# Linear attention and routed experts on one core: batches pipelined in stage A, routing shared between two engines, expert weights loaded later

## The chip, the cores and the metric

The kernel runs on one core of one Trainium2 chip. The metric is the device time of one launch in microseconds. TensorE appears in the profile as PE (matmuls) and PEld (weight loads), VectorE as DVE, ScalarE as ACT, GpSimd as POOL and the queue of SyncE, which issues most DMAs, as SPq.

## The reference

The input x is 16 batches of 512 tokens with 128 channels. Both branches read the normalised xn, and their sum is added to x.

```python
xn = _layernorm(x)
# attention
q, k, v = silu(xn @ Wq), silu(xn @ Wk), xn @ Wv          # 16 heads of 8
q, k = _lrpe(q, theta), _lrpe(k, theta)                  # cat(t*cos(pos*theta), t*sin(pos*theta))
out = ((q @ k.T) * tril) @ v                             # no softmax
out = (out @ Wo) * sigmoid(xn @ G1 @ G2)
out = layernorm(out) * gamma + beta
# experts: 3 of 12 for each token, weights by softmax of the 3 logits
y = sum over chosen e of w_e * (gelu(xn @ Wup[e] + bup[e]) @ Wdown[e] + bdown[e])
return x + out + y
```

## The kernel before

The work is cut into tiles of 128 tokens, called t, 64 in all; a batch b has four (chunks c = 0 to 3). Each engine has its own program, written out by hand, and semaphores order them. There are three stages.

**Stage A** goes over the 16 batches. SP loads x into a ring of four (`load_x`, L271). VectorE takes mean and variance (`statistics_and_choice`, L780: `bn_stats`, `bn_aggr`, then `shift` and `rstd` and the semaphore `mv_ready`); GpSimd raises to the power -0.5 (L412) and multiplies (L421); ScalarE normalises into `big` (L668); TensorE transposes (`transpose_rows`, L487), ScalarE copies the transposed batch out (`copy_T`, L675), TensorE multiplies by the router's weights (`router`, L494), ScalarE copies the logits (L680), and VectorE picks the best experts (`max`, `max_index`, two copies into `top_logit` and `top_expert`). VectorE does statistics of batch b+4 and choices of batch b in one call, with three `drain` instructions in it. After the first four statistics it works out all angles of the rotation in one run (L818 to L834).

**Between A and B** (the prologue of attention): TensorE projects the first three chunks (`project`, L513, and `values_gates`, L518), VectorE turns the choices into one-hot tables (`pick`, L859), TensorE counts them with matmuls against a triangle and against ones (`count_picks`, L544), VectorE reads the counts (`read_counts`, L866) and computes where each token's row goes: running sums (`expert_bases`, L873), `token_slots` (L886, L887), `pad_slots`, and `choice_slots(k)` for each of the three choices (L890 to L892). `tile_experts` (L912 to L919) finds which expert each of the 108 expert tiles uses.

**Stage B** is the attention, chunk by chunk. TensorE does the energies of the next chunk (L528), transposes, the projection three chunks ahead, the output with state (L574) and energy (L579), the state (L586). VectorE masks the energies (`mask_energy`, L941), which the next energies and the output wait for, and gates (`gate_out`, L948). The values go to DRAM (`keep_v`, L286) and come back in another layout (`load_vmask`, L292), all in order on SP. In batch 0, `route(c)` puts the rest of the routing between VectorE's chunks, and after batch 0 SP loads the weights of the first six expert tiles (`load_expert`, L340). Meanwhile GpSimd scatters each row of `big` to its three places in DRAM (192 indirect DMAs, L443).

**Stage C** goes over 108 expert tiles of 256 rows, six to a round: load the rows (L357, after all scatters), transpose (L618), copy (`copy_xT`, L1059), up (L628), gelu (L760), down (L639), bias and weight (`add_bias`, L1065, L1070), scatter of the results (L456). A tile's rows may be loaded only when the results of the tile six before it are stored. Before round 0, VectorE computes the variance of the attention's outputs (`out_moments`) and GpSimd takes its power (L412 again, `out_rstd`), which `finish` in the rounds needs. At the end the results are read back and added.

## Time and profile before

| what | us |
|---|---|
| median of 3 runs | 861.95 (860.84 to 862.71) |
| the profiled execution | 860.98 |
| its span, first to last instruction | 859.1 |
| stage A, up to the last logits | 61.8 |
| prologue, up to the second masked chunk | to 91.4 |
| stage B ends, first transposes of stage C | 391.3 |
| last matmul of stage C | 805.7 |

The span lies 1.9 us under the time of its own execution, which lies 1.0 us under the median. The profile's times count from the start of the span. A wait in brackets at the end of a row is the idle time of that engine just before the instruction, and what ended it.

### The profile page before, as it was taken

To read this page: it belongs to the slowest core of one execution; us is meant where nothing else is said; L and a number is where in the kernel's file an instruction comes from. 1 tells how busy PE (TensorE), PEld (TensorE's weight loads), DVE (VectorE), ACT (ScalarE), POOL (GpSimd) and SP (SyncE) were. 2 spreads that over 40 slices of the span, in tenths; PEclk is the share of its full clock that TensorE was granted. 3 is DMA by queue.
4 is the path that set the end of the run, shared out by engine and by line. 5 is a ranking of instruction groups with operands and counts; after the bars stand their busy time and mean duration, and the time that the engine had idled before them with its cause. 6 is when DMAs were issued, how large, how long until landed. Compare 5 with 4: busy or idle time off the path is not lost.

```text
span 859.1 us, 30549 instructions
## 1 busy us (share of the span) xinstructions
PE 754.4 (88%) x10982; PEld 696.8 (81%) x10982; DVE 482.1 (56%) x1422; ACT 373.7 (43%) x969; POOL 472.3 (55%) x568
## 2 busy tenths in 40 slices
PE   4793869999999999996999999999999999999500
PEld 4782868988889989995999999999999999999400
DVE  7886936666666666662344444444444444443186
ACT  4673425545455545542444444444444444444200
POOL 3320577777767777305556566666566656655400
PEclk9998879999999999997999999999999999999855
DMA  6431473333333333212577777877777777776299
GB/s 200 151 121 28 140 238 91 96 89 93 98 86 88 97 95 96 74 37 75 196 238 230 246 233 245 247 241 235 241 248 245 237 240 245 240 226 201 81 379 353
DMA packets 151426, 151.20 MB, mean 176 GB/s; under 512 B 50640, under 2 KB 128352, under 8 KB 151392
## 3 DMA queue, kind: packets, MB, share of 16 engines
q1 hardware_dynamic: 137760, 121.69, 47.2%
q0 software_dynamic: 13632, 29.09, 9.6%
q8 instruction: 17, 0.28, 0.1%
q14 instruction: 17, 0.14, 0.0%
HBM read 109.07 MB, written 41.65 MB: 175 GB/s over the span
## 4 chain that ended last, share of the span: by engine, by line
PE 51%; DMA 17%; SPq 15%; issue 7%; DVE 6%; ACT 2%; POOL 1%; DVEq 0%; POOLq 0%; ACTq 0%
PE bank L639 22%; DMA kept_v<-v_sb 11%; PE e_banks L628 11%; PE bank L628 11%; SPq L292 10%; DMA big<-y_rows 4%; PE e_banks L618 3%; SPq L282 2%; PE bank L513 1%; PE e_banks L528 1%; DVE stat L787 1%; DVE gate_all L1101 1%; SPq L286 1%; ACT big L668 1%; PE bank L579 1%
## 5 line engine op out<-in xcount | busy, mean ns | idle before, releaser
L456 POOL DMA_INDIRECT y_rows<-route_buf x216 | 210.1, 973 | 68.5 <-issue 65.9
L443 POOL DMA_INDIRECT rows_sorted<-big,pos_slot x192 | 188.2, 980 | 61.5 <-issue 60.7
L639 PEld LDWEIGHTS bank<-ring_w_all,energy_sb 128*128 128x128 f32 x1728 | 211.1, 193 | 5.5
L639 PE MATMUL bank<-ring_w_all,energy_sb 128*128 128x128 f32 x1728 | 211.3, 276 | 0.0
L1065 DVE TENSOR_TENSOR route_buf<-bank,ring_w_all 128x256 f32<-128x256 f32 x108 | 45.9, 425 | 216.2 <-PE bank L639 216.2
L760 ACT ACTIVATE energy_sb<-e_banks,ring_w_all 128x256 f32<-128x256 f32 x216 | 90.4, 470 | 119.7 <-PE e_banks L628 118.5
L760 ACT ACTIVATE energy_sb<-bank,ring_w_all 128x256 f32<-128x256 f32 x216 | 90.3, 470 | 111.2 <-PE bank L628 110.0
L941 DVE TENSOR_TENSOR energy_sb<-e_banks,cst 128x640 f32<-128x640 f32 x128 | 99.6, 819 | 52.4 <-PE e_banks L528 52.4
L628 PE MATMUL e_banks<-silu,ring_w_all 128*128 128x256 f32 x432 | 105.6, 389 | 5.0 <-issue 3.4
L628 PE MATMUL bank<-silu,ring_w_all 128*128 128x256 f32 x432 | 102.3, 380 | 0.0
L628 PEld LDWEIGHTS e_banks<-silu,ring_w_all 128*128 128x128 f32 x432 | 80.1, 196 | 14.6 <-issue 5.5
L454 POOL TENSOR_TENSOR turn<-cst 128x1 f32 (+1 forms) x108 | 34.3, 317 | 93.2 <-DVE route_buf L1070 93.1
L628 PEld LDWEIGHTS bank<-silu,ring_w_all 128*128 128x128 f32 x432 | 78.0, 191 | 8.3
L528 PE MATMUL e_banks<-roped,km 32*64 32x64 f32 (+3 forms) x4096 | 71.9, 252 | 10.3 <-DVE energy_sb L941 8.2
L528 PEld LDWEIGHTS e_banks<-roped,km 32*64 32x64 f32 x4096 | 63.0, 132 | 19.7 <-DVE energy_sb L941 8.3
L513 PE MATMUL bank<-xt,wqk 128*128 128x128 f32 x512 | 73.0, 288 | 3.6 <-ACT silu L702 3.6
L513 PEld LDWEIGHTS bank<-xt,wqk 128*128 128x128 f32 x512 | 65.5, 200 | 5.5 <-ACT silu L702 4.9
L709 ACT ACTIVATE km<-roped,cst 128x256 f32<-128x256 f32 x128 | 58.1, 505 | 0.5 <-DVE roped L960 0.5
L1070 DVE TENSOR_SCALAR route_buf<-route_buf 128x128 f32<-128x128 f32 x216 | 52.3, 284 | 3.8
L579 PE MATMUL bank<-energy_sb,vmask 128*32 128x128 f32 (+3 forms) x2048 | 51.6, 242 | 0.6 <-DMA vmask<-kept_v 0.6
L579 PEld LDWEIGHTS bank<-energy_sb,vmask 128*32 128x32 f32 x2048 | 49.7, 140 | 2.7 <-DMA vmask<-kept_v 0.8
L1059 DVE COPY silu<-e_banks 128x256 f32<-128x256 f32 x108 | 45.1, 418 | 11.5 <-POOL out_rstd L412 10.0
(116 smaller groups left out, 883.0 us busy)
## 6 DMA issues: line engine op xcount, KB each, us to landing
ring_w_all<-experts SPq DMA_DIRECT2D x108, 578.0 KB, 3.8
route_buf<-rows_sorted SPq DMA_DIRECT2D x108, 130.0 KB, 3.0
big<-y_rows SPq DMA_DIRECT2D x16, 768.0 KB, 8.2
energy_sb<-x SPq DMA_DIRECT2D x16, 256.0 KB, 3.2
kept_T<-ring_w_all SPq DMA_DIRECT2D x16, 256.0 KB, 2.1
xt<-kept_T SPq DMA_DIRECT2D x64, 64.0 KB
kept_v<-v_sb SPq DMA_DIRECT2D x64, 64.0 KB
vmask<-kept_v SPq DMA_DIRECT2D x256, 16.0 KB
```

The costliest lines, as they stand in the source:

```text
L292: sp.dma_start(vmask[c][KW * r:KW * (r + 1), :, KW * r:KW * (r + 1)], at(kept_v, CH * b + c)[:, KW * r:KW * (r + 1)].rearrange("(j m) w -> ...
L443: pool.indirect_dma_start(rows_sorted, bass.IndirectOffsetOnAxis(pos_slot[:, k, t:t + 1], 0), big_rows[:, t, :], None).then_inc(scattered, 16)
L456: pool.indirect_dma_start(y_rows, bass.IndirectOffsetOnAxis(ring_x[j][:, c, D:D + 1].bitcast(U32), 0), ring_y[j][:, c, :], None).then_inc( ...
L513: mm = pe.matmul(QK_BANK[:, i * P:(i + 1) * P], wqk[:, i, :], xt[c][:], start=True, stop=True)
L528: mm = pe.matmul(bank[g][64 * a:64 * a + 64, span(j)], km[c % 2][rows, a, j, :, :].rearrange("p x m -> p (x m)"), roped[c][rows, 2 * a, KW ...
L579: mm = pe.matmul(O_BANK[32 * g:32 * g + 32, KW * j:P], vmask[c][:, j, g:D:G], energy_of(c % 2)[:, g, span(j)], start=(c == 0 and j == 0), ...
L628: mm = pe.matmul(bank[2 + 2 * (j % 2) + f // 2][:, (f % 2) * MT:(f % 2 + 1) * MT], ring_w[j][:, f * P:(f + 1) * P], xT[j % 2], start=True, ...
L639: mm = pe.matmul(bank[6 + j % 2][:, c * D:(c + 1) * D], hid[j % 2][:, f, c * P:(c + 1) * P], ring_w[j][:, W_DOWN + f * D:W_DOWN + (f + 1) ...
L709: op = act.activation(km[c % 2][:, :, :, x, :], roped[c][:, 1:4:2, :].rearrange("p a (j m) -> p a j m", m=KW), ACT.Copy, scale=const("pair ...
L760: op = act.activation(hid[j % 2][:, f, :], bank[2 + 2 * (j % 2) + f // 2][:, (f % 2) * MT:(f % 2 + 1) * MT], ACT.Gelu, bias=ring_w[j][:, W ...
L941: dve.tensor_tensor(energy_of(c)[:, g:g + 2, :], e_banks[:, g:g + 2, 0:BLOCKS], const("causal").unsqueeze(1).broadcast_to([P, 2, BLOCKS]), ...
L1070: op = dve.tensor_scalar(ring_y[j][:, c, :], ring_y[j][:, c, :], ring_x[j][:, c, D + 1:ROW], None, ALU.mult)
```

## The change

- Stage A: VectorE's call becomes `group(i)`, which works on several batches, each at another step, so that no step needs a result of the same group; the drains go. The tables `top8` and `top8_at` cover all tiles, so that the two copies go, and the one-hot table is written for each batch. The angles are done one step in each group. x has a ring of six in another buffer.
- Chunks 0 to 2 of batch 0 are projected, and the first half of the counts taken, inside stage A, with the ScalarE, VectorE and SP work that belongs to them.
- The first energies come ahead of the second half of the counts; VectorE masks chunk 0 ahead of the routing; the twelve running sums become one scan over a table turned to (expert, tile) order.
- The product with the one-hot table and its sum over experts go to GpSimd (`choice_places`), for each choice just ahead of its 64 scatters; so does the sum for the pads.
- `tile_experts` goes to the last batch of stage B. Two experts' weights are loaded behind it, then four tiles of rows, then four more experts.
- TensorE transposes the first rows of stage C ahead of the last output projection; `finish` runs in rounds 1 to 16 instead of 0 to 15. Table loads of ScalarE are written by hand.

```diff
@@ sync
+                sp.dma_start(xin[b % X_RING], x_t[b]).then_inc(x_loaded[b % X_RING], 16)
...
+                if b == 12:
+                    sp.wait_ge(xnT_kept[1], 16)
+                    keep_v(0, 0)
+                    load_xt(1, 0)
...
             stage_b(0)
-            sp.wait_ge(slots_ready, K + 2)
-            for j in range(RING):
-                load_expert(0, j)
...
             stage_b(B - 1)
+            sp.wait_ge(tiles_ready, 1)
+            for j in range(2):
+                load_expert(0, j)
             sp.wait_ge(scattered, 16 * (PT + K * NT))
...
             for j in range(ROWS_AHEAD):
                 load_rows(0, j)
+            for j in range(2, RING):
+                load_expert(0, j)
             sp.wait_ge(gated_ready, NT)
@@ gpsimd
+            def sum_experts(out, a):
+                for n in (E // 2, E // 4):
+                    then(pool.tensor_tensor(a[:, :, 0:n], a[:, :, 0:n], a[:, :, n:2 * n], ALU.add))
+                then(pool.tensor_tensor(out, a[:, :, 0], a[:, :, 1], ALU.add))
+                then(pool.tensor_tensor(out, out, a[:, :, 2], ALU.add))
...
+            def choice_places(k):
+                then(pool.tensor_tensor(eq2.rearrange("p (t e) -> p t e", e=E), slot, onehot[k], ALU.mult))
+                sum_experts(place[:], eq2.rearrange("p (t e) -> p t e", e=E))
+                pool.tensor_copy(pos_slot[:, k, :], place[:]).then_inc(place_ready, 1)
...
             for k in range(K):
-                pool.wait_ge(slots_ready, k + 2)
+                choice_places(k)
+                pool.wait_ge(place_ready, k + 1)
                 pool.wait_ge(scattered, 16 * (PT + NT * k))
@@ tensor
+                if b in (7, 9, 12):
+                    project(0, (7, 9, 12).index(b))
+                    values_gates(0, (7, 9, 12).index(b))
+                if b == 13:
+                    pe.wait_ge(count_w_ready, 1)
+                    count_picks(0)
+            pe.wait_ge(logits_ready, B)
+            energy(0, 0)
+            count_picks(1)
...
             rows_T(0, 0)
             rows_T(0, 1)
+            out_proj(NT - 1, CH - 1)
             up(0, 0)
@@ scalar, after copy_logits(b)
+                if b == 8:
+                    act.wait_ge(angles_ready, 1)
+                    for a in range(2):
+                        op = act.activation(rot[:, a, :], rot[:, a, :], ACT.Sin)
+                    op.then_inc(rot_ready, 1)
+                    silus(0, 0)
+                    copy_vg(0, 0)
+                if b == 11:
+                    silus(0, 1)
+                    copy_vg(0, 1)
+                if b == 12:
+                    mask_keys(0, 0)
+                if b == 13:
+                    silus(0, 2)
+                if b == 14:
+                    mask_keys(0, 1)
+                    read_counts(0, 0)
+                    read_counts(1, 0)
@@ vector
+            for i in range(B + CHOICE_LAG + 2):
+                group(i)
...
+                if i < 11:
+                    angles(i)
+                if i == 14:
+                    dve.wait_ge(rot_ready, 1)
+                if i in (14, 16, 18):
+                    rope(0, (i - 14) // 2)
             def attention():
-                rope(0, 0)
-                rope(0, 1)
-                for i in range(4):
-                    read_counts(i)
-                rope(0, 2)
+                choice_gaps()
+                mask_energy(0, 0)
+                expert_bases()
+                pad_bases()
+                token_slots()
                 choice_weights()
-                expert_bases()
-                token_slots()
-                mask_energy(0, 0)
-                pad_slots()
-                choice_slots(0)
...
-                        if known(b, 0):
-                            route(c)
+                        if last and c in (1, 2):
+                            tile_experts(c - 1)
                 rounds(dve, 0, B, stage_b)
+                copy_xT(0, 0)
+                copy_xT(0, 1)
                 gate_out(NT - 1)
```

`group(i)` holds, in this order: shift and rstd of batch i-2, `bn_aggr` of i-1, `bn_stats` of i, `max_index` of i-6, the one-hot table of i-7, `max` of i-5, and waits only for results of earlier groups.

## Rows read from the trace of the kernel before

**Rows 1.** The cores view: span and mean granted TensorE clock.
```profile
core 0: 859.1 us, clock 0.951
```

**Rows 2.** The page's 40 slices of 21.5 us: busy tenths of TensorE, granted clock.
```profile
PE   4793869999999999996999999999999999999500
...
PEclk9998879999999999997999999999999999999855
```

**Rows 3.** The timeline of stage A: start, us, engine, line, operation, count.
```profile
11.74 0.87 DVE L818 TENSOR_SCALAR rot<-cst,theta_sb 128x512 f32<-128x512 f32 x2
...
20.66 0.69 DVE L834 TENSOR_SCALAR rot<-rot 128x1024 f32<-128x1024 f32 x1
...
43.36 0.72 PEld L487 LDWEIGHTS e_banks<-cst,big 128*128 128x128 f32 x4 [0.33 <-ACT big L668]
...
43.91 0.87 DVE L787 BATCH_NORM_STATS2 stat<-energy_sb 128x6 f32<-128x128 f32 x4
44.06 1.83 PEld L494 LDWEIGHTS e_banks<-wcat,ring_w_all 128*128 128x128 f32 x8
...
46.47 0.17 DVE L805 COPY top_logit<-top 128x12 f32<-128x12 f32 x1
...
46.63 0.90 DVE L787 BATCH_NORM_STATS2 stat<-energy_sb 128x6 f32<-128x128 f32 x4
```

**Rows 4.** The groups by line, 0 to 70 us: busy, mean ns, idle before.
```profile
L412 POOL TENSOR_TENSOR rstd<-rstd,cst 128x4 f32<-128x4 f32 x16 | 16.1, 1009 | 26.8 <-DVE rstd L799 26.7
...
L421 POOL TENSOR_TENSOR shift<-shift,rstd 128x4 f32<-128x4 f32 x16 | 3.6, 227 | 1.3
```

**Rows 5.** The timeline: the same eight projection matmuls in two places.
```profile
67.92 2.08 PE L513 MATMUL bank<-xt,wqk 128*128 128x128 f32 x8 [3.58 <-ACT silu L702]
...
92.95 1.06 PE L513 MATMUL bank<-xt,wqk 128*128 128x128 f32 x8
```

**Rows 6.** The timeline of the prologue, from the last logits to the second mask.
```profile
61.62 0.20 ACT L680 COPY logits<-e_banks 128x48 f32<-128x48 f32 x1 [1.51 <-PE e_banks L494]
...
77.08 0.35 DVE L925 TENSOR_REDUCE best<-choice_w 128x64 f32<-128x192 f32 x1
...
78.44 2.30 DVE L873 TENSOR_TENSOR_SCAN route_buf<-route_buf,per_expert 128x64 f32<-128x64 f32 x12
...
82.24 0.94 DVE L886 TENSOR_TENSOR route_buf<-route_buf 128x756 f32<-128x756 f32 x1
...
84.21 1.56 DVE L941 TENSOR_TENSOR energy_sb<-e_banks,cst 128x640 f32<-128x640 f32 x2
...
89.81 1.55 DVE L941 TENSOR_TENSOR energy_sb<-e_banks,cst 128x640 f32<-128x640 f32 x2
```

**Rows 7.** The timeline of stage B: the expert loads, the wait, masks of chunks 8, 63.
```profile
107.80 3.71 SPq L340 DMA_DIRECT2D ring_w_all<-experts  x4
...
123.52 0.87 PE L574 MATMUL bank<-roped,state_sb 128*32 128x128 f32 x12 [6.48 <-DMA vmask<-kept_v]
...
133.58 1.56 DVE L941 TENSOR_TENSOR energy_sb<-e_banks,cst 128x640 f32<-128x640 f32 x2 [0.77 <-PE e_banks L528]
...
384.45 1.56 DVE L941 TENSOR_TENSOR energy_sb<-e_banks,cst 128x640 f32<-128x640 f32 x2 [0.64 <-PE e_banks L528]
```

**Rows 8.** The timeline: routing on VectorE, GpSimd ahead of its scatters, the last scatter.
```profile
87.73 0.95 DVE L890 TENSOR_TENSOR route_buf<-route_buf,picks 128x768 f32<-128x768 f32 x1
...
99.58 0.45 POOL L437 TENSOR_SCALAR big<-cst 128x64 int32<-128x64 f32 x1 [4.67 <-DMA rows_sorted<-big,pad_slot]
...
353.43 0.96 POOL L443 DMA_INDIRECT rows_sorted<-big,pos_slot  x1 [0.31 <-issue]
```

**Rows 9.** The timeline between stages B and C.
```profile
391.27 1.11 PE L618 MATMUL e_banks<-cst,route_buf 128*128 128x128 f32 x4 [0.38 <-DVE gate_all L948]
...
393.53 10.56 POOL L412 TENSOR_TENSOR out_rstd<-out_rstd,cst 128x64 f32<-128x64 f32 x1 [39.14 <-DVE out_rstd L1034]
...
404.12 0.43 DVE L1059 COPY silu<-e_banks 128x256 f32<-128x256 f32 x1 [10.02 <-POOL out_rstd L412]
```

More of the change, by code:

```diff
@@ L206, in build @@
         per_expert = sb("per_expert", [P, 9, E])
+        place = sb("place", [P, NT])
+        pad_terms = sb("pad_terms", [P, PT, E])
+        pad_at = sb("pad_at", [P, PT])
         pos_slot = sb("pos_slot", [P, K, NT], U32)
@@ L808, in _ @@
-            for b in range(4):
-                statistics_and_choice(b, None)
-            dve.wait_ge(consts_loaded, 16)
-            dve.wait_ge(theta_loaded, 16)
-            for i, name in enumerate(("before", "ones")):
-                op = dve.tensor_copy(count_w[:, i, :], const(name))
-            op.then_inc(count_w_ready, 1)
-            for a in range(2):
-                ang = dve.tensor_scalar(rot[:, a, :], const("pos"), theta_sb[:, a:a + 1], None, ALU.mult)
-            then(ang)
+                        op = dve.max(top8[:, CH * b + c, :], logits[b % 3][:, c, :])
@@ L844, in over_tiles @@
                 return ap.unsqueeze(1).broadcast_to([P, NT, E])
-            onehot = [picks[:, k, :].rearrange("p (t e) -> p t e", e=E) for k in range(K)]
-            total, tiles, end, first, base, zero, before, pads_before, full = (per_expert[:, i, :] for i in range(9))
-            whole = base.bitcast(I32)
-            pad_terms = eq.rearrange("p t e -> p (t e)")[:, 0:PT * E].rearrange("p (t e) -> p t e", e=E)
-            pad_at = best[:, 0:PT]
+            zero = per_expert[:, 6, :]
+            whole = before.bitcast(I32)
@@ new lines, in token_slots, with pad_bases @@
+                then(dve.tensor_tensor(slot[:, 1:, :], slot[:, 1:, :], upto_et[:, :, :NT - 1].rearrange("p e t -> p t e"),
+                                       ALU.add))
+                dve.tensor_tensor(slot, slot, over_tiles(base), ALU.add).then_inc(slot_ready, 1)
+            def pad_bases():
+                total = upto_et[:, :, NT - 1]
+                then(dve.tensor_copy(whole, total))
+                then(dve.tensor_scalar(whole, whole, PR.bit_length() - 1, None, ALU.logical_shift_right))
+                then(dve.tensor_copy(full, whole))
@@ new lines, in tile_experts @@
+            def tile_experts(part):
+                if part == 0:
+                    dve.wait_ge(place_ready, K)
+                    then(dve.tensor_copy(ended[:, 0:E], end[0:1, :]))
+                w = SLOT_TILES // 2
+                s0 = part * w
+                grid = end_grid[:, 0:w * E].rearrange("p (s e) -> p s e", e=E)
+                then(dve.tensor_tensor(grid, const("slot")[0:1, s0:s0 + w].unsqueeze(2).broadcast_to([1, w, E]),
+                                       ended[:, 0:E].unsqueeze(1).broadcast_to([1, w, E]), ALU.is_ge))
+                then(dve.tensor_reduce(ended[:, E + s0:E + s0 + w], grid, AX.X, ALU.add))
+                if part == 1:
+                    dve.tensor_scalar(tile_expert[:], ended[:, E:E + SLOT_TILES], float(E - 1), None, ALU.min
+                                      ).then_inc(tiles_ready, 1)
```

391 lines of the change are left out of this document (204 added, 187 removed).

## The prediction

> **What bounds the kernel now.** I read the cores view first [rows 1], then the slices [rows 2], and from there the timeline where TensorE is not full. TensorE is full from about 130 us to the end of stage B and through stage C; the holes are the head (0 to 130 us), the step from B to C at 390 us, and the DMA tail after 805 us, which the change leaves alone. So the change can win in the head and at the step, and nowhere else.
>
> In stage A one batch takes 2.72 us, from one batch's statistics to the next [rows 3]. Two engines are near that. VectorE fills it: statistics at 43.91 us, the copies that close the batch at 46.47, the next batch right behind. TensorE needs 0.72 us for the transposes' weights and 1.83 for the router's, 2.55 together. These are slow matmuls: eight projections of the same form took 2.08 us at 67.92 us and 1.06 at 92.95 [rows 5]. The slices print a granted clock of 9 tenths for stage A [rows 2], but the durations are those of the lower of the two levels, 1.2 GHz, though TensorE was nearly always busy. I go by the durations.
>
> After the last logits at 61.82 us the work is serial. Logits, one-hot tables, counts, running sums, slots, first mask: the mask of chunk 1 starts at 89.81 [rows 6]. Then chunk 8 is masked only at 133.58, 43.8 us for seven chunks, where the 55 chunks from there to the last at 384.45 take 250.9, or 4.56 each [rows 7]. The surplus, 43.8 - 7 x 4.56 = 11.9 us, is VectorE's routing between chunks and the wait of 6.48 us for masked values, which stand on SP's queue behind six expert loads begun at 107.80.
>
> **Stage A, part by part.** VectorE: without the drains (three gaps of about 0.07 us) and with one table of 144 elements in place of two copies, a group is about 2.5 us by the same rows, so VectorE wins 0.2 us a batch at most. The angles filled 11.74 to 21.35 us in one run [rows 3], 9.6 us, in which no statistics ran; the same eleven steps now lie in groups 0 to 10. They still have to be done. VectorE waits for the constants until about 6.6 us (GpSimd and TensorE do now); groups 1 to 9 then hold 9 x 1.4 us of statistics, 4.7 of choices (from group 5 on) and 8.4 of the angles, which gives batch 8's moments at 32.3; with GpSimd's 1.24 [rows 4] and ScalarE's normalise batch 8 is there at about 35.4 us. From there TensorE decides. It has eight transposes (0.72 each) and nine routers (1.83) left, and gets three projections (2.08, and with the values about 2.9 each at this level) and half the counts (1.05): 5.8 + 16.5 + 8.7 + 1.0, with 0.2 us between batches, 33.5 us. Stage A's last router so ends at about 69 to 70 us, where the last logits now come at 61.8: **stage A gets longer by 8 to 9 us**, since work that stood behind it is put on an engine that was nearly full. The waits that come with it: TensorE's projection waits for ScalarE's silu of the one before, with the next transposes behind it; ScalarE's silu waits for the projection, with the next normalise behind it; VectorE's `max` waits for logits, with the next batch's `mv_ready` behind it. Each has about a batch of lead, so I cost them at nothing while the period is TensorE's; without the lead each projection costs up to its own 2.9 us. ScalarE's extra, two sines, three silus and the copies, is about 7 us in eight batches beside 2.4 a batch; still under TensorE. On SP the early `keep_v` and `load_xt` stand behind waits of their own batch, so nothing queues that is due. The ring of six covers a load time that is not late now: nothing.
>
> First rule against this: the Trainium skill, "TensorE: Matmul & The Clock Gate", section "What's actually happening", says that activity releases a throttle which is the default. By that, denser work would lift stage A to the upper level. Rows 3 and 5 show a stage A that was busy and stayed low, so my sum stays low; the other outcome is the second rival.
>
> **Prologue.** What is left behind the last logits (70.4 us): three groups' remains (1.8), the gaps (0.4), the mask of chunk 0 (1.56, its energies are ready), then VectorE alone: one read of counts (0.5), one scan, about eleven small steps, the slots, the weights. Twelve scans of 64 took 2.30 [rows 6]; one of 768 is at most that and, with one start in place of twelve, I take 1.4. Seven small steps lie between 80.74 and 82.24, 0.21 each: 2.5 with the pads' table. The slots take 82.24 to 84.21, 2.0; the weights 77.08 to 78.44, 1.4 [rows 6]. 70.4 + 1.8 + 0.4 + 1.5 + 0.5 + 1.4 + 2.5 + 2.0 + 1.4 = 81.9 for the mask of chunk 1, against 89.8: 7.9 us earlier, although stage A ended later. Its routing after that is GpSimd's, so chunk 2's mask follows its energies at 85.3 instead of 94.5.
>
> **First chunks.** No routing on VectorE and no expert loads on SP: six chunks of 4.56 from 85.3, with 1.5 for TensorE's low level after its wait, put chunk 8 at 114.1 instead of 133.6: **19.5 us**. Stage B then runs at TensorE's pace as before and keeps it.
>
> **GpSimd's part.** `choice_places` is a product of 768 elements and a sum over experts, 1536 element results in five steps, and a cast. The trace has no such step on GpSimd. VectorE took 0.95 for the product [rows 8], which would give 2.5 with its small steps: the lower end. On GpSimd a product of 4 took 0.23 [rows 4] and a step of 64 took 0.45 [rows 8], 3.7 ns an element: about 7 us. The far end is the power, 4 elements in 1.01 [rows 4] and 64 in 10.56 [rows 9], 0.16 us an element, 250 us. I take 7, since products and one-input steps are nearest. Then the pads' scatters start at 83 and end at 89 us, the first choice's 64 scatters start near 96 instead of 100, and two more of 7 us in the chain bring the last from 353.4 to about 363. Stage C needs it 3 us ahead of its first transposes, at 391.3 - 20 - 3 = 368: hidden by 5 us. Without that cover every microsecond of `choice_places` counts three times.
>
> Second rule against it: the Trainium skill, "GPSIMD Engine Reference", section "Engine selection", says not to put two-input elementwise work on GpSimd, about twice as slow as VectorE. From its 4497 ns for 2048 elements a choice would be an estimated 4 us with its starts, and the sum would be the same, since the step is hidden either way; no row of before shows the pair of engines on one step.
>
> **Step from B to C.** `tile_experts` (about 3.8 us on VectorE) now lies in the last two chunks with little to cover it: the last gate comes 1.5 us later. Behind SP's wait for it stand two expert loads, then the rows, so that the first transposes come, in the old frame, at about 395 instead of 391.27. Against that, `copy_xT` of tile 2 no longer stands behind a `finish` that waited 10.02 us for GpSimd's power [rows 9]; tile 2's up matmuls start at about 404.9 by their own chain, where they now start behind that wait at 404.6 and at the low level, so that tile 3 would be 2.6 us earlier. But the power itself starts later, near 399.6, because the last projection stands behind the rows; GpSimd's first result scatters wait for it (10.56), tile 6's rows wait for those, and tile 6 gives about 2.5 us back. Sum: nothing, between 6 lost and 3 won.
>
> **Rivals.**
> 1. *Stage A lifts to the upper level.* Dense projections do what routers did not. Then TensorE's 33.5 us are about 17 and ScalarE becomes the bound at about 64 us, 6 earlier: 836. For: the clock had risen by 92.95 us after dense work [rows 5]. Against: the routers between, which ran 30 us at the low level.
> 2. *Late weights.* Two loads and the rows queue on the same rings, the next four behind them; the six took until the wait ended at 123.52, some 15 us, beside scatters [rows 7]. The step then loses 6: 848.
> 3. *GpSimd's routing becomes the bound, and the kernel slower.* With a cost c per choice the last scatter lands at about 342 + 3c; it delays stage C from c = 9 and eats the whole gain from c = 16. At 20 us a choice: 862 + 12 = 874. For: GpSimd's power took 0.16 us an element [rows 9]. Against: plain steps in rows 4 and 8. Between 9 and 16 us it would be 845 to 862.
> 4. *It doesn't do what it says*: the projections in stage A stall TensorE and ScalarE on each other in turn, so stage A grows by three times 2.9 more: 851.
>
> **How the numbers follow.** The profiled execution took 860.98; 19.5 off the head and nothing at the step leave 841.5, and 1.0 more for the median's distance, about 842. Chances: forecast 0.52 (837 to 846), rival 1 0.20, rival 2 0.12, rival 3 0.06 slower and 0.04 in between, rival 4 0.06. Range 833 to 851: the forecast, rivals 1, 2 and 4. About 0.2% (1.7 us) is what a measurement here can tell from no change: faster 0.92, the same 0.02, slower 0.06.
>
> **What would show it.** In the new profile: the last logits at 69 to 71 us with router loads of 1.83 (rival 1: about 64 us, loads of 0.9); mask of chunk 1 near 82 and of chunk 8 near 114; no wait for masked values in the first two batches; `choice_places` about 7 us on GpSimd and the last scatter before 368; the last energies' mask near 365; the first transposes of stage C some 17 us earlier, up matmuls of tile 2 without the 10 us wait. The forecast is wrong if chunk 8 comes after 122 us, if GpSimd's scatters end after the last mask, or if stage C's first round shows waits of more than 6 us for weights or rows.

## The result and the profile after

The changed kernel, called after below, took **836.96 us** (median of 4 runs, 835.1 to 838.61) beside 862.32 of the kernel before: ratio 0.972 (its time over that of the kernel before, run beside it), 95% interval 0.9692 to 0.9748. The forecast was 842.0, its range 833 to 851. The profiled execution took 838.22 us; its rows below answer to [rows 1] and [rows 2] (cores, then slices of 20.9 us: TensorE's busy tenths and its granted clock).

```profile
core 0: 836.4 us, clock 0.946
```

```profile
PE   2897999999999999959999999999999999999400
PEclk9966999999999999979999999999999999999855
```

TensorE is full from the fifth slice (84 us) on, where it had holes up to 130 us [rows 2]; the 18th still has one, the step from stage B to C. The granted clock has a dent in slices 3 and 4.

Stage A, selected rows from the timeline of TensorE and ScalarE (start, us, engine, line; L549 are a batch's router, L558 a projection with eight matmuls, L590 half of the counts, L743 a batch's logits):

```profile
34.05 1.83 PEld L549 LDWEIGHTS e_banks<-wcat,ring_w_all 128*128 128x128 f32 x8
39.37 2.05 PE L558 MATMUL bank<-xt,wqk 128*128 128x128 f32 x8
44.29 0.97 PEld L549 LDWEIGHTS e_banks<-wcat,ring_w_all 128*128 128x128 f32 x8
45.89 1.35 PE L558 MATMUL bank<-xt,wqk 128*128 128x128 f32 x8 [0.54 <-ACT silu L758]
48.54 1.83 PEld L549 LDWEIGHTS e_banks<-wcat,ring_w_all 128*128 128x128 f32 x8
60.35 2.08 PE L590 MATMUL bank<-picks,count_w 128*128 128x384 bf16 x6
62.86 2.31 PEld L549 LDWEIGHTS e_banks<-wcat,ring_w_all 128*128 128x128 f32 x16
66.28 0.25 ACT L743 COPY logits<-e_banks 128x48 f32<-128x48 f32 x1
```

The same router takes 1.83 us, then 0.97, then 1.83 again, and the last two together 2.31. TensorE came to its upper level behind the first projection and behind the counts. It fell back during the second projection, which took 1.35 us; behind the second and the third (55.23, 2.05 us) the routers took 1.83 again. The last logits come at 66.28 us (61.62 in [rows 6], forecast 70.4).

VectorE's prologue and first masks (timeline):

```profile
68.26 1.55 DVE L1018 TENSOR_TENSOR energy_sb<-e_banks,cst 128x640 f32<-128x640 f32 x2
70.27 0.80 DVE L952 COPY route_buf<-bank 128x384 f32<-128x384 f32 x1 [0.44 <-PE bank L590]
71.10 1.76 DVE L957 TENSOR_TENSOR_SCAN route_buf<-route_buf 128x768 f32<-128x768 f32 x1
...
75.32 1.51 DVE L968 TENSOR_TENSOR route_buf<-route_buf 128x756 f32<-128x756 f32 x1
...
78.99 1.54 DVE L1018 TENSOR_TENSOR energy_sb<-e_banks,cst 128x640 f32<-128x640 f32 x2
82.46 1.55 DVE L1018 TENSOR_TENSOR energy_sb<-e_banks,cst 128x640 f32<-128x640 f32 x2 [0.80 <-PE e_banks L573]
...
111.15 1.55 DVE L1018 TENSOR_TENSOR energy_sb<-e_banks,cst 128x640 f32<-128x640 f32 x2 [0.84 <-PE e_banks L573]
...
361.98 1.55 DVE L1018 TENSOR_TENSOR energy_sb<-e_banks,cst 128x640 f32<-128x640 f32 x2
```

Chunk 0 is masked at 68.26, chunk 1 at 78.99 (89.81 in [rows 6]), chunk 8 at 111.15 and chunk 63 at 361.98 (133.58 and 384.45 in [rows 7]): 22.4 us won by chunk 8 and not one more behind it. Stage A gives back 4.7 of them (last logits at 66.28, not 61.62), the way from there to the mask of chunk 1 wins 15.5 (12.7 us in the place of 28.2), and chunks 1 to 8 win 11.6 (32.2 in the place of 43.8).

GpSimd's tables for the first choice, with VectorE's rotation beside them, and the last scatter (timeline):

```profile
84.93 2.45 DVE L1037 TENSOR_TENSOR roped<-silu,rot 128x512 f32<-128x512 f32 x1 [0.71 <-ACT silu L758]
85.17 1.66 POOL L471 TENSOR_TENSOR route_buf<-route_buf,picks 128x768 f32<-128x768 f32 x1
86.90 1.96 POOL L459 TENSOR_TENSOR route_buf<-route_buf 128x384 f32<-128x384 f32 x2
...
90.08 0.76 POOL L492 TENSOR_SCALAR big<-cst 128x64 int32<-128x64 f32 x1
...
350.19 0.96 POOL L498 DMA_INDIRECT rows_sorted<-big,pos_slot  x1 [0.30 <-issue]
```

From 85.17 to 90.08 a choice took 4.9 us (forecast 7), and the last scatter came at 350.19 (353.43 in [rows 8], forecast 363).

The step from stage B to C (timeline):

```profile
366.86 1.50 SPq L357 DMA_DIRECT2D ring_w_all<-experts  x2
368.41 1.97 SPq L373 DMA_DIRECT2D route_buf<-rows_sorted  x4
371.12 3.65 SPq L357 DMA_DIRECT2D ring_w_all<-experts  x4
373.87 1.14 PE L675 MATMUL e_banks<-cst,route_buf 128*128 128x128 f32 x4 [6.37 <-DMA route_buf<-rows_sorted]
378.07 10.56 POOL L431 TENSOR_TENSOR out_rstd<-out_rstd,cst 128x64 f32<-128x64 f32 x1 [26.92 <-DVE out_rstd L1120]
...
394.81 0.44 PE L675 MATMUL e_banks<-cst,route_buf 128*128 128x128 f32 x2 [1.46 <-DMA route_buf<-rows_sorted]
```

The first transposes come at 373.87, 17.4 us earlier than before (391.27), so 5.1 of the 22.4 are lost here, to rows that stand on SP behind its wait for the experts' table (written at 365.33) and two expert loads; the loads themselves are 1.55 us of it (366.86 to 368.41). Stage C gets 5.5 back. The table cuts the span of every kernel of this study into the same stretches, each from its profile (masks of chunks 8 and 63, first transposes of stage C, end of the last matmul, end of the span):

| kernel | to chunk 8 | 8 to 63 | 63 to first transposes | to last matmul | tail | span |
|---|---|---|---|---|---|---|
| before | 133.58 | 250.87 | 6.82 | 414.39 | 53.4 | 859.1 |
| **after** | 111.15 | 250.83 | 11.89 | 408.90 | 53.6 | 836.4 |
| projections behind | 108.80 | 254.35 | 12.43 | 409.81 | 53.7 | 839.1 |
| drains | 115.34 | 256.18 | 12.31 | 409.37 | 53.6 | 846.8 |
| places on VectorE | 115.12 | 253.95 | 11.91 | 412.34 | 53.8 | 847.1 |
| dense stage A | 108.31 | 253.29 | 11.78 | 409.84 | 53.6 | 836.8 |
| 12 more on GpSimd | 110.92 | 250.78 | 61.61 | 410.06 | 53.5 | 886.9 |
| finish from 0 | 109.75 | 255.39 | 12.12 | 415.58 | 53.8 | 846.6 |
| rows first | 109.45 | 254.60 | 6.39 | 410.20 | 53.7 | 834.3 |
| experts spread | 110.95 | 252.62 | 7.54 | 409.52 | 53.3 | 833.9 |
| keep first | 111.44 | 252.15 | 12.03 | 412.91 | 53.7 | 842.2 |
| loads cut | 116.15 | 363.13 | 13.70 | 409.93 | 53.4 | 956.3 |
| angles and ring | 115.46 | 260.10 | 12.04 | 410.81 | 53.8 | 852.2 |
| all three edits | 107.96 | 251.24 | 5.36 | 409.16 | 53.3 | 827.0 |

"Finish from 0" and "rows first" run the same program as after up to the last masks. In these three the first two columns, 109.45 to 111.15 and 250.8 to 255.4, say how far one execution differs from another: a few us here are no effect of an edit. The last logits differ as well, 64.44 to 67.04 us in seven profiles of kernels with the same stage A, and so does the column to the last matmul, 408.90 (after's) to 412.91 in nine kernels with the same stage C.

### The profile page after: what moved, and what is told of

Its sections match the earlier page's. It is cut to its first block, busy times and chain, and to the rows that moved or that the text cites. A ratio compares the mean times of both kernels' runs of the same rounds, so it can differ in the third digit from the quotient of the medians.

```text
span 836.4 us, 30480 instructions
## 1 busy us (share of the span) xinstructions
PE 748.8 (90%) x10982; PEld 691.1 (83%) x10982; DVE 468.6 (56%) x1375; ACT 374.1 (45%) x971; POOL 491.1 (59%) x595
## 4 chain that ended last, share of the span: by engine, by line
PE 81%; DMA 8%; DVE 6%; POOL 3%; issue 1%; ACT 1%; SPq 1%; POOLq 0%; DVEq 0%; ACTq 0%
PE bank L696 21%; PE bank L685 10%; PE e_banks L685 10%; PE e_banks L573 8%; PE bank L558 7%; PE bank L644 5%; DMA big<-y_rows 4%; PE bank L563 4%; PE bank L651 3%; PE bank L639 3%; PE e_banks L675 3%; PE bank L627 2%; PE bank L581 2%; DMA route_buf<-rows_sorted 2%; PE e_banks L549 1%; POOL out_rstd L431 1%
## 5 line engine op out<-in xcount | busy, mean ns | idle before, releaser
L685 PE MATMUL e_banks<-silu,ring_w_all 128*128 128x256 f32 x432 | 103.5, 383 | 0.0
L573 PEld LDWEIGHTS e_banks<-roped,km 32*64 32x64 f32 x4096 | 63.5, 133 | 14.7 <-DVE energy_sb L1018 2.6
L558 PE MATMUL bank<-xt,wqk 128*128 128x128 f32 x512 | 73.2, 288 | 0.5 <-ACT silu L758 0.5
L558 PEld LDWEIGHTS bank<-xt,wqk 128*128 128x128 f32 x512 | 65.7, 201 | 1.2 <-ACT silu L758 0.6
L1037 DVE TENSOR_TENSOR roped<-silu,rot 128x512 f32<-128x512 f32 x64 | 47.4, 741 | 7.6 <-ACT silu L758 5.3
```

What stands on the lines that cost most here:

```text
L558: mm = pe.matmul(QK_BANK[:, i * P:(i + 1) * P], wqk[:, i, :], xt[c][:], start=True, stop=True)
L573: mm = pe.matmul(bank[g][64 * a:64 * a + 64, span(j)], km[c % 2][rows, a, j, :, :].rearrange("p x m -> p (x m)"), roped[c][rows, 2 * a, KW ...
L685: mm = pe.matmul(bank[2 + 2 * (j % 2) + f // 2][:, (f % 2) * MT:(f % 2 + 1) * MT], ring_w[j][:, f * P:(f + 1) * P], xT[j % 2], start=True, ...
L1037: dve.tensor_tensor(roped[c][:].rearrange("p (a i) s -> p a i s", a=2), silu[:].rearrange("p (a i) s -> p a i s", a=2), rot[:, :, c * P:(c ...
```

## Experiments: stage A

**Projections back behind stage A** (with half of the counts):

```diff
-                if b in (7, 9, 12):
-                    project(0, (7, 9, 12).index(b))
-                    values_gates(0, (7, 9, 12).index(b))
...
+            for c in range(LAG):
+                project(0, c)
+                values_gates(0, c)
+            pe.wait_ge(count_w_ready, 1)
+            count_picks(0)
```

> The three first projections, their ScalarE, VectorE and SP work and the first half of the counts stand behind stage A again; all else is as in the changed kernel. My theory: in stage A they cost TensorE their own time, about 9.5 us at or near the low level, and save more than that behind it. Then the last logits come at 57 to 60 us instead of 66.3, the chain projection, silu, rope, projection takes some 12 us behind them, the mask of chunk 1 starts at about 84 instead of 79.0 and the time is about 5 us over the changed kernel's, near 842. Rival (they only change place): the mask of chunk 1 at 79 and the time within 1 us of 837. Rival (they are most of the gain): the mask at 90 and the time near 849.

838.27 us (837.47 to 841.29), ratio 0.9718 (0.9701 to 0.9734): the same as with the projections inside. The last logits come at 56.80 us and the mask of chunk 1 at 74.90, 4.1 earlier than after and 9 earlier than the theory had it. This part of the change brings nothing: inside stage A the projections even cost the head 4.1 us at chunk 1 and 2.4 at chunk 8, and the time doesn't show it.

**One dense matmul of 512 columns ahead of each of 13 routers**, its result unused:

```diff
+                if b < 13:
+                    pe.matmul(S_BANK, const("ident"), xnT_st[b % 4], start=True, stop=True)
```

> One more matmul of 512 columns (unit matrix against the transposed batch, its result read by nobody) ahead of the router of batches 0 to 12, so TensorE does more in stage A; the rest is the changed kernel. If stage A's slow matmuls are due to what the routers leave TensorE to do, the denser work lifts the level: the weight loads of four routers take about 0.95 us instead of 1.83, the added matmul about 1.05, and the last logits come at 62 to 66 us, the time 1 to 4 us under 837 or the same. If the level stays, each added matmul costs about 2.1 us: the last logits at 85 to 93 us and the time 20 to 27 us over 837.

Stage A's last logits came at 61.68 us, 4.6 earlier with 13 matmuls more; 838.55 us (836.38 to 841.42), ratio 0.9726 (0.9697 to 0.9756). The router of one batch (timeline), then the stretch 48 to 56 us in the windows view of this kernel, of after and of the projections behind (busy us of PE, PEld, DVE, ACT, POOL with counts, then granted clock, DMA share, GB/s):

```profile
48.65 0.19 PEld L551 LDWEIGHTS e_banks<-wcat,ring_w_all 128*128 128x128 f32 x1 [0.24 <-issue]
49.08 0.86 PEld L551 LDWEIGHTS e_banks<-wcat,ring_w_all 128*128 128x128 f32 x7 [0.24 <-issue]
```

```profile
48.00:56.00 8.00, 7.75 (x51) 6.10 (x50) 6.53 (x61) 7.55 (x24) 3.62 (x6) 1.00 0.33 117
```

```profile
48.00:56.00 8.00, 8.00 (x40) 8.00 (x39) 6.40 (x59) 7.63 (x24) 3.62 (x6) 0.50 0.33 116
```

```profile
48.00:56.00 8.00, 8.00 (x41) 8.00 (x40) 4.43 (x49) 5.14 (x14) 1.55 (x3) 1.00 0.35 131
```

With the dense matmul the eight router loads take 0.19 + 0.86 = 1.05 us in the place of 1.83, in every batch with such a matmul from 28 us on. That is rival 1's mechanism, made on purpose: denser work lifts the level. The Trainium skill, "TensorE: Matmul & The Clock Gate", section "What's actually happening", says that activity releases a throttle which is the default; the trace agrees (1.05 against 1.83). The granted clock is printed as 1.00 in the third kernel, whose routers took 1.83 there, as 0.50 in after, whose routers took the same 1.83, and as 1.00 here. In these traces it stands at 1.00 until the first change that the trace records, whatever the durations, and agrees with them from there on: in after 1.00 from 30 to 42 us (routers 1.83), 1.00 from 43.5 to 46.5 (0.97), 0.50 from 47 to 63.5 (1.83). Ahead of that change the durations of a known form tell the level. And 4.6 us of head are not 4.6 us of time: 2.8 are left at chunk 8, and stage B took 2.5 more, within what one execution differs from another.

**The three drains of a group back on VectorE:**

```diff
                     for c in range(CH):
                         op = dve.bn_aggr(mv[b % 2][:, c, :], stat[b % 2][:, c, :])
                     op.then_inc(mv_done, 1)
+                dve.drain()
...
+                dve.drain()
...
+                dve.drain()
```

> Three drains on VectorE in each group of stage A, as many as before the change; nothing else differs from the changed kernel. My theory: VectorE decides the pace only up to batch 8, so the drains cost at most 3 x 0.07 us in some nine groups: the last logits at 66.3 to 68.3, the time 0 to 2 us over 837. Rival (the drains were what bound stage A): 16 groups lengthened by 0.2 us and more, and the waits behind them, the time 4 us or more over 837.

844.72 us (843.07 to 848.62), ratio 0.9789 (0.9771 to 0.9807): 7.8 slower than after, where the theory allowed 2. The last logits are 2.5 later, chunk 8 is 4.2, and stage B, where no drain stands, takes 5.4 more, 0.8 of it beyond the spread. The waits view of TensorE, 108 to 362 us, says what for (us in total, times, longest):

```profile
PE bank L639 <- DMA vmask<-kept_v: 3.2, 5, 1.1
PE bank L644 <- DMA vmask<-kept_v: 1.1, 1, 1.1
```

The same view of after has no row. What ties these waits to the drains isn't shown. Stage B's trip of the values through DRAM is the subject of the last experiments.

**Angles in one run and a ring of four again:**

```diff
-X_RING = 6
+X_RING = 4
...
-                if i < 11:
-                    angles(i)
+                if i == 4:
+                    for a in range(11):
+                        angles(a)
```

> Two parts of the change undone: the angles run again in one piece on VectorE, behind the group of batch 4, and the x ring has four buffers again. Theory (both only move work, TensorE at its low level sets the end of stage A from the ninth batch on, and a wait for x is not what is late): the last logits within 1 us of 66.28, 836 to 839 us. Rival (spreading the angles is what lets TensorE have its batches early: one run of 9.6 us leaves TensorE without transposes, and its level falls): the last logits 4 to 8 us later, and 840 to 845 us.

855.94 us (852.9 to 857.87) beside 869.16 (865.75 to 872.57) of the kernel before: ratio 0.9855 (0.982 to 0.9889). This kernel and the last three of the study ran where the kernel before took 0.8% longer than beside the others, so they are compared by ratio: 0.9855 against 0.972, 0.0135 of the time before, some 11.6 us, worse than after. VectorE's waits up to 67 us, and TensorE's up to 70 us:

```profile
DVE stat L879 <- DMA ring_w_all<-x: 16.9, 8, 4.3
```

```profile
PE e_banks L542 <- ACT big L731: 18.0, 9, 9.8
```

After's rows are 3.3 us in one wait for x, and 6.7 in six waits, longest 3.9, for normalised batches. With the angles in one run TensorE stood still for 9.8 us at 18 to 28 us, and with four buffers x is late eight times. The last logits come at 70.44, 4.2 later, as the rival had it; chunk 8 is 4.3 later and stage B takes 260.1. The kernel before has both parts too, and there VectorE waits for x only twice, 5.2 us in all, the last time at 6.83; six of the eight waits here come from 33.7 us on, long behind the angles. In `group(i)` a batch's `rstd` comes two groups behind its statistics, so x is held longer. These rows suggest that the new order is what needs six buffers, but the two parts weren't tried one by one.

## Experiments: the routing on GpSimd

**The first choice's tables, and the next two, back on VectorE, in batch 0:**

```diff
-                choice_places(k)
...
+                        if known(b, 0) and c < 2:
+                            choice_slots(c + 1)
```

> The product and the sum that give each choice its places are VectorE's again, the first ahead of the mask of chunk 1 and the others behind chunks 0 and 1 of the attention; GpSimd only scatters. My theory: each is about 2.1 us on VectorE, the first wholly on the path (mask of chunk 1 at 81.1 instead of 79.0), the others partly (chunks 1 to 3 take 0.5 to 2 us longer each): the time 3 to 5 us over 837; the last scatter comes some 12 us earlier, which changes nothing. Rival (TensorE's low level hides VectorE there): no more than 1 us over 837.

845.57 us (842.7 to 848.95), ratio 0.9794 (0.9768 to 0.9821), 8.6 slower, where 3 to 5 were expected. Chunk 1 is masked 2.9 later, chunk 2 4.1, chunk 8 4.0; the last scatter comes at 345.37, 4.8 earlier (12 expected), where nobody needs it earlier. So moving the tables is worth about 4 us of head; the rest, 3.1 in stage B and 3.4 in stage C, is not tied to the edit by a row.

**Twelve more products of 768 elements for each choice on GpSimd:**

```diff
+                for _ in range(12):
+                    then(pool.tensor_tensor(eq2.rearrange("p (t e) -> p t e", e=E), slot, onehot[k], ALU.mult))
```

> Twelve more products of 768 elements on GpSimd for each of the three choices' tables (their result is thrown away). A product took 1.66 us in the changed kernel, so a choice costs some 20 to 21 us more and the last scatter, at 350.2 us there, should land at about 412. Theory 1 (GpSimd's routing is hidden until stage C's first transposes need it, some 368 us, and counts in full from there): about 44 us longer, 881 us. Rival (the scatters themselves, not the tables, pace GpSimd, and the tables fit in GpSimd's idle time): last scatter near 350, time within 2 us of the changed kernel. Rival (VectorE and GpSimd slow each other while both work, as rope beside the product took 2.45 us in the place of 0.69): the masks of stage B fall behind as well, and the first tens of us of stage B lose several us more, above 885.

888.72 us (one run; 881 expected). The last scatter and stage C's first transposes:

```profile
418.69 0.96 POOL L500 DMA_INDIRECT rows_sorted<-big,pos_slot  x1 [0.31 <-issue]
```

```profile
423.31 1.16 PE L677 MATMUL e_banks<-cst,route_buf 128*128 128x128 f32 x4 [56.20 <-DMA route_buf<-rows_sorted]
```

The last scatter is 68.5 us later, 22.8 a choice (20 to 21 expected), and the first transposes follow it by 4.6. Up to chunk 63 nothing is late (361.70): GpSimd's longer tables don't slow stage B. With 4.6 us from scatter to transposes, after's scatters could end at 373.87 - 4.6 = 369.3; 19.1 us are free, or 6.4 for each of three choices. So rival 3's point was 4.9 + 6.4 = 11.3 us a choice (the prediction said 9), and the real price is well under it.

## Experiments: the step from B to C

**`finish` in rounds 0 to 15 again:**

```diff
-            rounds(sp, 1, B + 1, stage_c_finish)
+            rounds(sp, 0, B, stage_c_finish)
...
-                        finish(n - 1, j, res_c, norm_c)
+                        finish(n, j, res_c, norm_c)
```

> Stage C's result of a tile is finished in the rounds 0 to 15 again, as in the kernel before, and not in 1 to 16. Theory 1 (the wait of 10 us of tile 2's copy for GpSimd's power was worth what tile 3's up matmuls won beyond the head, 25.3 against 22.4 us, 2.9): the copy of tile 2 waits some 10 us for the power again, tile 3 is 3 to 5 us later, and the time is 840 to 842. Rival (tile 6 takes it back anyway, since its rows wait for the result scatters that wait for the power): TensorE reaches tile 7 at the same time as in the changed kernel, 837 within 1.5.

845.08 us (839.04 to 848.42), ratio 0.977 (0.972 to 0.9819). VectorE's wait for GpSimd's power (waits view, 370 to 440 us), and the up matmuls of tile 2 (timeline):

```profile
DVE silu L1011 <- POOL out_rstd L430: 10.7, 1, 10.7
```

```profile
392.58 3.75 PE L684 MATMUL e_banks<-silu,ring_w_all 128*128 128x256 f32 x8 [5.73 <-issue]
```

The wait of [rows 9] is back, TensorE stands 5.7 us and runs its next eight matmuls in 3.75 us, where after took 1.89 for the same at 382.22. Stage C takes 6.7 us more than in after, and by tile 7 all of it is there: its up matmuls start 36.2 us behind the first transposes, in after 29.3, in the kernel before 34.9. Of the 10.2 us between the two profiled runs, 4.6 lie in stage B, which the edit doesn't touch, and the interval of the ratio overlaps after's; the rows carry this reading, not the median.

**Rows ahead of all expert loads, the last projection ahead of the first transposes:**

```diff
-            sp.wait_ge(tiles_ready, 1)
-            for j in range(2):
-                load_expert(0, j)
-
...
-            for j in range(2, RING):
+            sp.wait_ge(tiles_ready, 1)
+            for j in range(RING):
...
+            out_proj(NT - 1, CH - 1)
             rows_T(0, 0)
```

> On SP the rows of stage C's first tiles are loaded ahead of SP's wait for the experts' tiles and all six expert loads behind them; the last chunk's projection, its gate and result statistics go ahead of the first transposes and their copies, so that GpSimd's power can begin earlier. Theory 1 (the step from stage B to C is set by the rows standing behind the experts' loads on SP: the first transposes waited 6.37 us for rows): first transposes 3 to 5 us earlier than 373.87, and the power 3 earlier, so that tile 6's wait of 1.5 to 2.4 us goes as well; 832 to 834 us. Rival (weights end the step, the experts' loads take some 4 us behind the rows): the first transposes come earlier, but the first up matmuls wait for weights, and the time stays within 1.5 us of the changed kernel. Rival (the six loads together crowd the rows' queues): 839 or more.

835.2 us (832.81 to 836.12), ratio 0.9669 (0.9646 to 0.9692). The step takes 6.39 us in the place of 11.89, the wait for rows at the first transposes is gone, and tile 6 doesn't wait:

```profile
370.44 1.06 PE L672 MATMUL e_banks<-cst,route_buf 128*128 128x128 f32 x4
```

The up matmuls now come 3.2 us behind the first transposes and wait 2.17 of that for VectorE's copy, not for weights. The median fell by less, 1.8 us, and the two intervals touch. Between the two profiles, 1.7 us of head and 5.5 of the step are won, and 3.8 in stage B and 1.3 in stage C are lost.

**Experts worked out in batch 0, one load after each of batches 1 to 6:**

```diff
+            for b in range(1, 1 + RING):
+                stage_b(b)
+                load_expert(0, b - 1)
...
-                        if last and c in (1, 2):
+                        if known(b, 0) and c in (1, 2):
                             tile_experts(c - 1)
```

> The experts of the tiles are worked out in batch 0 and not in the last one, and one of the six expert loads is issued after each of the batches 1 to 6; the rows of stage C come right at the end of stage B, the last projection ahead of the first transposes. Theory 1 (the step from B to C is set by the loads and by VectorE's tile_experts in the last chunks): the head is 2 to 4 us later by the table of experts (3.8 us on VectorE, partly beside TensorE), the step 5 to 8 earlier, together 831 to 836. Rival (each load holds SP's queue, and the masked values of stage B behind it come late, as six loads cost a wait of 6.48 us in the kernel before): a wait of 1 to 2 us in each of six batches, 838 to 845, with TensorE's waits for masked values in the batches 1 to 6.

833.53 us (832.04 to 835.82), ratio 0.9653 (0.9629 to 0.9678): 3.4 under after, outside its interval. The step takes 7.54 us. The rival's price is there, but small (waits of TensorE, 108 to 362 us):

```profile
PE bank L637 <- DMA vmask<-kept_v: 1.8, 1, 1.8
```

## Experiments: the values' trip through DRAM

SP does three things for each chunk, in this order: four loads of masked values (`load_vmask`), which wait for the write of that chunk, the next tokens (`load_xt`), and the write of a later chunk's values (`keep_v`). SP's part of after's timeline, with ScalarE's copy that `keep_v` waits for:

```profile
251.72 0.27 ACT L774 COPY v_sb<-bank 128x128 f32<-128x128 f32 x1 [0.75 <-PE bank L563]
252.30 0.37 SPq L298 DMA_DIRECT2D kept_v<-v_sb  x1
254.26 1.85 SPq L304 DMA_DIRECT2D vmask<-kept_v  x4
256.37 0.27 ACT L774 COPY v_sb<-bank 128x128 f32<-128x128 f32 x1 [0.77 <-PE bank L563]
256.40 0.35 SPq L294 DMA_DIRECT2D xt<-kept_T  x1
257.00 0.37 SPq L298 DMA_DIRECT2D kept_v<-v_sb  x1
```

The write at 257.00 looks prompt, but counted through the run (64 copies, 64 writes) it is that of the copy at 251.72: 5.3 us late. SP is one chunk behind all through stage B. Its own round, write (254.26 - 252.30 = 1.96 us), loads 1.85, then the tokens, is 257.00 - 252.30 = 4.70 us. From chunk 10 to 58 the rounds take 4.24 to 5.12 us, 4.58 on average, and SP waits in them for nothing but its own writes. That is no shorter than TensorE's 4.56, so it never catches up.

**`keep_v` ahead of `load_xt`:**

```diff
+                    if not (last and c >= 2):
+                        keep_v(b + (c + 2) // CH, (c + 2) % CH)
                     if not (last or known(b, B - 2) and c >= 2):
                         load_xt(b + (c + 6) // CH, (c + 6) % CH)
-                    if not (last and c >= 2):
-                        keep_v(b + (c + 2) // CH, (c + 2) % CH)
```

> On SP each chunk's copy of its values to DRAM (keep_v) goes ahead of the load of a later chunk's transposed tokens (load_xt), and nothing else differs from the changed kernel. Four profiles of the same head and stage B took 250.8, 250.8, 254.6 and 255.4 us from the mask of chunk 8 to that of chunk 63, and what differs is a few waits of TensorE of 0.3 to 1.8 us for masked values. Theory (the trip of the values through DRAM, copy, write, four loads, stands within about 1.5 us of two chunks' time, and keep_v once late behind load_xt makes it later): stage B takes 250.8 to 252 without such waits, and the median falls by 1 to 2 us, to 835 to 836. Rival (the write itself takes longer now and then, 3.2 us in the place of 1.6, and SP's order has no part in it): within 1 us of the changed kernel, 836 to 838.5, with the waits still there.

839.23 us (835.76 to 844.02), ratio 0.9644 (0.9619 to 0.967). The same stretch:

```profile
253.21 0.27 ACT L774 COPY v_sb<-bank 128x128 f32<-128x128 f32 x1 [0.68 <-PE bank L563]
253.82 0.37 SPq L298 DMA_DIRECT2D kept_v<-v_sb  x1
254.49 0.35 SPq L294 DMA_DIRECT2D xt<-kept_T  x1
255.85 1.85 SPq L304 DMA_DIRECT2D vmask<-kept_v  x4
```

The tokens now go out while the write is under way, so SP's rounds are shorter, 3.7 to 4.3 us in chunks 9 to 14, until it has caught up. The write follows its own copy by about 0.6 us from chunk 16 on, and up to chunk 61 the loads begin 8.3 to 10.3 us ahead of their use, where after's began 3.5 to 5.6 ahead. TensorE has no wait for masked values in stage B, as in after's own profile. That SP's lag is healed is shown. What it is worth alone isn't: by ratio it is 0.8% better than after, in us it isn't, and after was not run beside it.

**The four loads cut into eight, same bytes:**

```diff
                 for r in range(R):
+                    for h in range(2):
+                        js = slice(h * KB // 2, (h + 1) * KB // 2)
...
-                wait(pe, vmask_loaded[c], 16 * R * (b + 1))
+                wait(pe, vmask_loaded[c], 32 * R * (b + 1))
```

> The four loads of a chunk's masked values are cut in two, so SP issues eight in their place, with the same bytes. Four take 1.9 to 2.8 us to issue, so the last lands some 1.2 to 2.5 us later. Theory (stage B stands at the edge between TensorE's own pace, 4.56 us a chunk, and the values' trip of 7.8 to 9 us in two chunks): TensorE waits for masked values in most chunks, 0.2 to 0.6 us each, stage B takes 265 to 285 us in the place of 251 to 255, and the time is 850 to 870. Rival (the trip has ample room, and the few waits come from something else): stage B at 251 to 256, the time 836 to 839.

959.42 us (958.16 to 962.81), ratio 1.1056 (1.1022 to 1.1089), far past what was expected. SP and TensorE (timeline), and TensorE's largest wait of the run:

```profile
201.73 3.96 SPq L306 DMA_DIRECT2D vmask<-kept_v  x8
206.53 0.37 SPq L298 DMA_DIRECT2D kept_v<-v_sb  x1
207.31 0.83 PE L646 MATMUL bank<-energy_sb,vmask 128*32 128x128 f32 x32 [2.99 <-DMA vmask<-kept_v]
208.74 3.85 SPq L306 DMA_DIRECT2D vmask<-kept_v  x8
```

```profile
PE bank L641 <- DMA vmask<-kept_v: 49.4, 28, 4.3
```

Stage B's pace goes from 4.56 to 363.13 / 55 = 6.60 us a chunk, 2.04 more, and the loads take 3.85 in the place of 1.85, 2.0 more. Every microsecond on SP counts whole: SP's round is the pace here, and in after it is only just not. The expectation took the trip's delay as something to be hidden in two chunks; it is a loop on one queue, in which nothing hides.

**All three edits** (experts spread, dense stage A, `keep_v` first), their diffs as above:

> Three edits together: the experts of the tiles in batch 0 with one expert load after each of the batches 1 to 6 and the last projection ahead of the first transposes (833.5 us alone); the 13 dense matmuls in stage A (the last logits 4.6 us earlier alone, 838.6); keep_v ahead of load_xt. If the head's gain is lost to the values' trip and keep_first heals that, 829 to 832. If the head's gain is lost whatever SP's order is, 832.5 to 834.5, as the first edit alone.

**828.71 us** (827.28 to 828.99), ratio 0.9532 (0.951 to 0.9553), better than either kernel. By the table against after: 3.2 us at chunk 8, 6.5 at the step, 0.4 given back in stage B.

## Why the prediction came out 5 us high

The direction, the chief place (the head up to chunk 8) and what hides GpSimd's work were as argued. The prediction's own sum, 841.5 + 1.0, is 842.5, which it gave as about 842. Of the 5.0 us between 842.0 and 836.96, 2.9 are the head (22.4 won, not 19.5), 0.4 the step and stage C, and the rest the median, put above the profiled sum and found 1.3 under the profiled run. The time stands at the lower edge of the forecast's 837 to 846 and next to the 836 of rival 1. The latter is in part luck: the level rose in only a part of stage A, and where it was lifted on purpose the time was no lower (838.55). By its steps:

- **"My sum stays low"** (TensorE's level): mis-sized. Stage A's last logits came at 66.28, not 70.4. From batch 7's router to the end of the last one TensorE took 27.6 us (37.59 to 65.17), not 33.5. Four of the nine last routers and one of the three projections ran short, worth 3.5 us; the batches at the lower level came 2.45 us apart (48.54, 50.99), not the sum's 2.75. Rival 1 (where the prediction says "the second rival", this one is meant) was half right; with dense work in nearly all of stage A the last logits come at 61.68, near the 64 that it gave.
- **Stage A gets longer:** held (61.62 to 66.28). Half of the counts took 2.08 us, not the 1.05 of the sum. That the projections gain by being moved was neither claimed nor so.
- **"The ring of six covers a load time that is not late now: nothing":** failed. The load was not late in the old order; in the new one, with four buffers and the angles in one run, VectorE waits 16.9 us for x. The ring's own share of that wasn't measured. Nor do the angles only "still have to be done": in one run they leave TensorE without work for 9.8 us.
- **The drains at 0.2 us a batch:** close for stage A (2.5 us in all); not seen were the 5.4 in stage B, of which 4.6 lie within what one execution differs from another. The time as a whole was 7.8 longer.
- **Prologue:** 70.4 + 11.5 = 81.9 was forecast, 66.28 + 12.7 = 78.99 came. The scan took 1.76, not 1.4, the counts 0.80, not 0.5, and the slots' first addition 1.51 in the place of 0.94 [rows 6].
- **First chunks, 19.5 us:** 22.4; from chunk 2 to 8 it took 28.7 us as forecast (28.8), and TensorE's wait of 6.48 us for masked values [rows 7] is gone. Of what is new between the last logits and chunk 8, only the tables' move was put back by itself, about 4 us; what the single scan, the masks and energies put first, and batch 0 without expert loads are worth each is argued from the rows, not shown.
- **"Stage B then runs at TensorE's pace as before":** the number held (250.83), the reason was incomplete. SP's round is as long as TensorE's, and lengthened by 2.0 us it sets the pace alone.
- **`choice_places`, 7 us:** 4.9. The product took 1.66 where VectorE took 0.95 [rows 8], 1.7 times; the Trainium skill, "GPSIMD Engine Reference", section "Engine selection", has about twice, and the estimate from its figure, 4 us, was nearer than my 7. It was hidden by 19 us, not 5.
- **The step, "sum: nothing, between 6 lost and 3 won":** the sum held by a larger win. 5.1 were lost, as named, to SP's wait and the loads ahead of the rows; 5.5 came back in stage C, since the wait for the power cost more than its 2.6 (6.7 when put back). Tiles 6 and 7 gave some back, with 1.46 and 0.40 us of waits.

Rival 2 (848) didn't come, since weights were never last; rival 3 needed more than 11 us a choice; rival 4 showed 0.54 us of stall on a projection, not 2.9.

## What to carry to other kernels

Lay out the round of each in-order queue, the waits for its own transfers included, and compare it with the pace of the bound engine: where both are alike, any delay in the loop counts whole, and the order of two issues can give the slack back. Move long one-off work in pieces, but check by putting it back that the move itself paid; here spreading did, and moving projections didn't. When an engine runs at its lower level among sparse work, a little dense work of no use can shorten the stage (66.28 to 61.68 us here); by itself it did not shorten the kernel (838.55), so look whether the time that it frees is lost behind it.

## What the runs showed of the hardware that was not expected

- VectorE and GpSimd hold each other up: the rotation took 2.45 us at 84.93 while GpSimd's product of 768 ran, against a median of 0.69. The product itself took its 1.66, as at 172.41 and 262.86. GpSimd's product of 48 elements took 1.50 us at 75.49 beside VectorE's addition of 756, itself 1.51 where it took 0.94 before. The Trainium skill, "SBUF — State Buffer", section "Who interferes with whom", puts it to one pair of ports with an exclusive lock; that the rotation ended 0.55 us behind the product (87.38 and 86.83) agrees with it, though the rotation is recorded as begun 0.24 us ahead of the product.
- A granted clock printed as 1.00 and one printed as 0.50 stood over routers of the same 1.83 us; the 1.00 was printed ahead of the first change that the trace records.
- Twice as many loads with the same bytes took SP twice as long (1.85 and 3.85 us), about 0.5 us each.
